# Two graph-attention layers on one core: in layer 2 a sign moves from VectorE to ScalarE, and the joint of a block is written as two tensor-tensor instructions

## The diff under test

In layer 2 `VECTOR_SIGNS` goes from units 5 and 7 to unit 6. The joint of a block's results, eight scalar-tensor-tensor instructions of 65 columns, becomes one multiply and one add over all 8 x 65 columns. The steps stand at units 0, 0.5, 1, 1.5, 2.5 and 4 instead of 0, 1, 2, 3 and 4; a half stands for the place between the two masks of the next unit. The new names in `xy5` change no address.

```diff
-STEPS_AT = ((1, 1.5, 2, 2.5, 3, 4, 4.5, 5, 5.5, 6.5, 7), (0, 1, 2, 3, 4))
-VECTOR_SIGNS = (5, 7)
+STEPS_AT = ((1, 1.5, 2, 2.5, 3, 4, 4.5, 5, 5.5, 6.5, 7), (0, 0.5, 1, 1.5, 2.5, 4))
+VECTOR_SIGNS = (6,)
...
             m = flat["acc"].rearrange("p (k r w) -> p k r w", r=2, w=65)
-            for k in range(KW):
-                last = nc.vector.scalar_tensor_tensor(out=flat["sum"][:, 65 * k:65 * k + 65], in0=m[:, k, 1, :],
-                                                      scalar=factor1[:, k:k + 1], in1=m[:, k, 0, :], op0=ALU.mult, op1=ALU.add)
-            last.then_inc(L1["sum_done"], 1)
+            nc.vector.tensor_tensor(m[:, :, 1, :], m[:, :, 1, :], factor1.unsqueeze(2).broadcast_to([P, KW, 65]),
+                                    ALU.mult).then_inc(L1["comb_done"], 1)
+
+        def vector_sum1(dve, p, b, hh):
+            m = flat["acc"].rearrange("p (k r w) -> p k r w", r=2, w=65)
+            dve.wait_ge(L1["comb_done"], p + 1)
+            nc.vector.tensor_tensor(flat["sum"].rearrange("p (k w) -> p k w", w=65), m[:, :, 1, :], m[:, :, 0, :],
+                                    ALU.add).then_inc(L1["sum_done"], 1)
...
-            results1 = (vector_high1, vector_join1, vector_rden1, vector_divide1, vector_add1)
+            results1 = (vector_high1, vector_join1, vector_sum1, vector_rden1, vector_divide1, vector_add1)
...
                     def edge_between():
+                        for m, step in enumerate(results1):
+                            if at[m] == g - 0.5:
+                                step(dve, p - 1, *before)
                         if g + 1 in taken:
                             vector_sign1(hh, g + 1)
```

More of the change, by code:

```diff
@@ L193, in xy5 @@
             H, Wd = L["H"], L["Wd"]
-            return xy[:, 0:T * H * 4 * Wd].rearrange("p (t h k r w) -> p t h k r w", h=H, k=2, r=2, w=Wd)
+            return xy[:, 0:T * H * 4 * Wd].rearrange("p (t h k z c) -> p t h k z c", h=H, k=2, z=2, c=Wd)
         def vals3(L):
```

## The program it belongs to

```python
h = relu(layernorm(x));  x = x + gnn0(h, ...)     # layer 1: one head
h = relu(layernorm(x));  x = x + gnn1(h, adj, ...)  # layer 2: two heads of 64
# layer 2, N = 4096:
W1h, W2h, W3h = ((h @ W.T + b).reshape(n, 2, 64) for each)
s1 = einsum('nhc,hc->nh', W1h, a1); s2 = einsum('nhc,hc->nh', W2h, a2)
e = leaky_relu(s1[:, None, :] + s2[None, :, :], 0.2)
e = where(adj[:, :, None] == 1, e, NEG)
att = softmax(e, axis=1)
h_prime = einsum('ijh,jhc->ihc', att, W3h)
```

## Baseline

| | |
|---|---|
| time, median of 3 runs | 601.98 us (601.87 to 603.2) |
| the profiled execution's own time | 602.91 us |
| its span | 601.1 us |
| TensorE matmul busy | 539.6 us (90%) |
| VectorE busy | 546.4 us (91%) |
| ScalarE busy | 468.5 us (78%) |
| L260, a sign on ScalarE | 237 of 1136 ns |
| in the second part (330 us on), VectorE's wait for ScalarE's read of the banks (L485) | 13.3 us |
| in the same part, ScalarE's wait for TensorE (L473) | 23.4 us, 12 times |
| in the same part, VectorE's wait for signs (L373) | 1.5 us, 6 times |

### Its profile

How to read it: one execution, slowest core, us unless ns; L and a number is a source line. 1 busy time by engine, 2 the same in 40 slices (tenths; PEclk the granted TensorE clock), 3 DMA queues, 4 the chain that set the end, 5 groups by cost and what they waited for, 6 DMA issues and landing times.

```text
span 601.1 us, 16448 instructions
## 1 busy us (share of the span) xinstructions
PE 539.6 (90%) x6474; PEld 483.6 (80%) x6474; DVE 546.4 (91%) x982; ACT 468.5 (78%) x633; POOL 22.2 (4%) x20
## 2 busy tenths in 40 slices
PE   5979999999999999999546689999999999999994
PEld 5648888888888888888436578989898998989994
DVE  3699999899898989898999999999899989999893
ACT  0669994959595959553497889899898989899860
POOL 1300001010101011010000000000000000000000
PEclk9989999999999999999859999999999999999998
DMA  8976398989898989898208877876879497881000
GB/s 267 310 254 210 105 337 282 304 280 319 273 306 284 312 280 308 277 313 312 74 11 316 310 277 255 299 290 217 282 273 333 159 347 253 271 325 37 2 20 21
DMA packets 64205, 145.85 MB, mean 243 GB/s; under 512 B 5592, under 2 KB 13464, under 8 KB 64152
## 3 DMA queue, kind: packets, MB, share of 16 engines
q1 hardware_dynamic: 59416, 142.72, 69.1%
q10 hardware_dynamic: 4736, 2.36, 1.5%
HBM read 142.94 MB, written 2.13 MB: 241 GB/s over the span
## 4 chain that ended last, share of the span: by engine, by line
PE 56%; DVE 22%; issue 14%; ACT 6%; DMA 1%; DVEq 1%; SPq 0%; ACTq 0%
PE banks L426 33%; PE banks L397 18%; DVE mask L377 5%; DVE mask L373 5%; ACT sign L236 3%; PE banks L1411 2%; DVE comb_fix L494 2%; DVE featT L346 1%; PE banks L1416 1%; ACT sign L260 1%; ACT vals L1036 1%; ACT xy L763 1%; DMA featT<-in_inlayer2T 1%; DVE f1bc L346 1%; DVE x L513 1%
## 5 line engine op out<-in xcount | busy, mean ns | idle before, releaser
L397 PE MATMUL banks<-xy,mask 128*128 128x130 f16 x4096 | 252.9, 220 | 20.9 <-issue 13.0
L397 PEld LDWEIGHTS banks<-xy,mask 128*128 128x128 fp8e4 x4096 | 237.5, 97 | 29.4 <-issue 24.8
L260 ACT ACTIVATE sign<-edge,nfc 128x1024 int8<-128x1024 f32 x237 | 248.5, 1136 | 0.8 <-DMA edge<-f_rows 0.8
L426 PE MATMUL banks<-xy,mask 128*128 128x258 f16 x2048 | 232.4, 274 | 4.6 <-DVE mask L324 4.3
L426 PEld LDWEIGHTS banks<-xy,mask 128*128 128x128 fp8e4 x2048 | 200.1, 98 | 36.0 <-issue 5.1
L236 ACT ACTIVATE sign<-f1bc,nfc 128x512 int8 (+1 forms) x256 | 160.6, 717 | 0.2 <-issue 0.2
L306 DVE TENSOR_SCALAR edge<-raw 128x2048 int8<-128x2048 int32 x64 | 78.1, 1223 | 0.1
L455 ACT ACTIVATE tb<-banks,uvcur 128x258 f32<-128x258 f32 x32 | 15.1, 472 | 57.8 <-PE banks L426 57.8
L316 DVE TENSOR_TENSOR mask<-edge,sign 128x512 int32<-128x512 int32 x64 | 43.8, 684 | 1.9 <-ACT sign L236 0.8
L324 DVE TENSOR_TENSOR mask<-edge,mask 128x512 int32<-128x512 int32 x64 | 44.0, 688 | 0.1
L373 DVE TENSOR_TENSOR mask<-f1bc,sign 128x1024 int32<-128x1024 int32 x32 | 38.9, 1215 | 1.5 <-ACT sign L260 1.5
(11 more groups left out here) (139 smaller groups left out, 316.9 us busy)
## 6 DMA issues: line engine op xcount, KB each, us to landing
raw<-in_adjT SPq DMA_DIRECT2D x128, 1024.0 KB, 5.4
edge<-f_rows SPq DMA_DIRECT2D x8, 512.0 KB, 6.9
x<-in_x ACTq DMA_DIRECT2D x4, 512.0 KB, 12.8
featT<-in_inlayer2T SPq DMA_DIRECT2D x4, 512.0 KB, 8.3
result<-x SPq DMA_DIRECT2D x3, 512.0 KB, 4.0
result<-x SPq DMA_DIRECT2D x2, 256.0 KB, 2.6
mask<-in_W ACTq DMA_DIRECT2D x2, 64.0 KB, 6.4
mask<-in_W SPq DMA_DIRECT2D x1, 64.0 KB, 2.1
```

Source lines behind the costliest of these rows:

```text
L260: last = nc.scalar.activation(sign1(g)[:, j * WB:(j + 1) * WB], f1row[:, hh, :], ACT.Sign, bias=nfc[:, G * g + j, 2 + hh:3 + hh], scale=-1.0)
L397: mm = nc.tensor.matmul(bank[k][:, 130 * kind:130 * kind + 130], mask1(g, kind)[:, c], v[:, G * g + j, hh, kind, :, :], start=False, stop= ...
L426: mm = nc.tensor.matmul(sums(L, k, 0)[kind], mask_of(L, g, kind, 0)[:, c], v[:, t, 0, kind, :, :], start=begin, stop=end)
```

## On the chip

Run time stayed within half a per cent, down by 0.29%.

The changed kernel took 600.69 us (median of 12 runs, 600.29 to 602.11) beside 602.32 us for the kernel before, measured again with it (12 runs). The ratio is 0.9971, 95% interval 0.9963 to 0.9979: by the ratio 1.75 us less, between 1.3 and 2.2. That is a gain of 0.29%, just within 0.3%; the interval reaches to both sides of that bound.

A forecast was written before the change was run, and what follows sets the result against it. A loop of waits, with no engine full, was taken to bound the pass. Six passes saving 2.7 us in all plus 0.3 us in the tail gave -3.0 us, so 599.0 us, range 597.2 to 601.2.

The forecast's parts named there:

- What bounds the pass: In a 34.16 us pass no engine is full; a loop of waits through ScalarE, VectorE and TensorE sets it.
- What is removed from VectorE: On VectorE's stretch of the loop: one sign and a faster joint, 0.67 + 0.35, about 1.0 us a pass.
- Part of it is lost to ScalarE's signs: VectorE waits at unit 4; unit 5's signs come 1.04 us later, about 0.5 us after VectorE gets there.
- So the loop shortens by about 0.45 us: Each of six passes falls to 33.7 us, with ScalarE all but full: -2.7 us.
- The way to slower: ScalarE becomes the bound, late at unit 5 and the bank read; six passes grow 0.4 us each, 604.4 us; slower 0.05.
- its floor of 33.4 us a pass: ScalarE's own sum of work in a pass if VectorE is never starved, giving 597.2 us.

## Afterwards

### Why the prediction was right, and where it missed

The prediction was 599.0 us with a range of 597.2 to 601.2; the time is 600.69 us, in the range and in the direction forecast, but the gain is 1.75 us where 3.0 was said. "Faster by over 0.3%" had been given 0.74; the measured 0.29% falls on the other side, which had 0.21. The number is inside because the range was wide enough for a step that failed.

**What bounds the pass: right.** It named a loop of waits rather than a full engine: ScalarE reads the banks, a sign releases VectorE, VectorE's masks release TensorE, whose last units release the read. The profile after still has the loop, though the gate in it is now the mask of unit 5 and no longer that of unit 6. With one sign placed for unit 3 instead of unit 6, the same work on every engine, a pass took 33.42 us instead of 33.92; no engine's sum of work explains that difference.

**What is removed from VectorE: right.** About 1.0 us a pass, 0.67 us for a sign and 0.35 us for the joint; the two new instructions took 694 ns each where 692 was assumed.

**Part of it is lost to ScalarE's signs: right.** The prediction counted a wait of about 0.5 us; in the changed kernel's trace VectorE lost 0.20 + 0.14 + 0.14 = 0.48 us at units 3, 4 and 5. The first two use up the joint's 0.35 us. With the sign moved but the joint left in eight instructions, six passes took 203.54 us, to the hundredth what they took with the whole change; with the joint changed alone they took 204.91 us, and 204.90 before. So the joint's shortening buys nothing in a pass, only 0.23 us in the tail (0.3 us predicted), and the whole gain of a pass comes from the sign.

**"So the loop shortens by about 0.45 us": this step failed, by half.** A pass fell from 34.15 to 33.92 us, 0.23 us. The prediction followed the loop only through the mask of unit 6 and took TensorE's last two units, 7.53 us, as a fixed piece behind it. That mask did come as much earlier as expected: counted from the start of unit 1's mask, it ended after 24.71 us before (449.98 + 1.22 - 426.49) and after 24.18 us now (449.82 + 1.21 - 426.85). But in the program TensorE does unit 5 first, and the mask of unit 5 did not come earlier: it ended 20.64 us after the start of unit 1's mask before (447.13 - 426.49) and 20.79 us after it now (447.64 - 426.85). The joint's 0.35 us were saved ahead of it and 0.48 us of waits added; VectorE's sign for unit 6 now stands ahead of it, where the sign for unit 5 did before. So TensorE starts unit 5 about 0.15 us later and runs units 5, 6 and 7 back to back, 11.22 us. Before, it had lost 0.38 us from start to start by waiting for the mask of unit 6 (a unit took 4.07 us where it takes 3.69 back to back). The 0.38 us gained less the 0.15 us lost is the 0.23 us of a pass. With the sign put behind the mask of unit 5, TensorE waited for unit 6 again (0.44 us) and the pass was 33.85 us: the gate had moved, but unit 6's first mask, which reads the sign just ahead of it, then came 0.22 us later.

**Main cause of the measured outcome.** Moving one sign a pass from VectorE to ScalarE shortens each of six passes by 0.23 us, 1.36 us in all: TensorE no longer waits ahead of unit 6 (0.38 us from start to start), but starts unit 5 0.15 us later. The two-instruction joint adds 0.23 us in the tail. The sign alone gave a ratio of 0.998 (0.997 to 0.999), the joint alone 0.9991 (0.9981 to 1.0001); the two gains add up to the 0.29% of the whole, within their intervals. The other 0.8 us a pass taken from VectorE turned into waits: the 0.48 us at units 3 to 5, and longer waits at other units (those shown for signs came to 5.9 us from 350 us on where they were 1.5, while its wait for ScalarE's read of the banks fell from 13.3 to 10.4 us).

**The way to slower** did not come about. ScalarE's wait ahead of the first read of a pass fell from about 1.6 to 0.3 us, so it was near its floor of 33.4 us a pass but not at it. By the Trainium skill, "Perfetto Trace Analysis", section "Optimizing Scalar/DVE Operations", moving work to ScalarE may pay where VectorE is saturated. This case agrees in direction: VectorE was busy 91% of the span, and a pass became 0.23 us shorter. Which unit keeps VectorE's one sign counted for more: with it in unit 3 instead of 6 the gain was 0.73 us a pass (34.15 - 33.42).

### What to carry to other kernels

In a loop of waits, the gain from work taken off one engine is capped by the slack of every other path that runs beside it; before counting a saving, look at how long the engine that follows waits at each step, and count it from start to start (here 0.38 us, where the brackets showed 0.22), and ask whether the step ahead of that one comes earlier too. When one engine feeds another in order, relieve the feeder ahead of the place where the other catches up, not behind it: with the same work on each engine the change gained three times as much a pass with the sign kept at unit 3 (0.73 us) as at unit 6 (0.23 us). And between two engines that alternate, an item made just ahead of a gate delays the gate, while one made just ahead of its own reader makes the reader wait.

### What the hardware showed beyond that

- An instruction of VectorE that reads what the one ahead wrote started later here than one that doesn't: 0.88 us (0.85 in every other pass) against 0.66 us after a sign of 0.75 us, and 0.73 us after a multiply of 0.70 us in the tail (594.60 - 593.87) against 0.61 us inside the pass, where the instruction behind the same multiply does not read it. A dependent pair so took 0.12 to 0.22 us more than an independent one. The Trainium skill, "VectorE: DVE Perf Modes", section "The DRAIN you can't avoid", has a chain of VectorE copies taking equally long with a semaphore after each and with one after the last only. Every dependent instruction here also waits for a semaphore that the one ahead raises; no run here separates the reading from the semaphore, so whether that statement holds for these pairs is open.
- The start of layer 2's steady passes differed between the traced executions, though the edits change nothing that runs ahead of it: the first read of the banks fell at 353.77 to 355.50 us in the six traces. In the one at 355.50 the granted clock from 300 to 320 us was 0.50, the lower level of 1.2 GHz, where the kernel before showed 0.65 (354.70). But the one at 353.77 had 0.52, so the clock alone doesn't explain it; the cause stays open. This spread of 1.7 us is as large as the whole gain, which is why the passes were compared inside one trace.
